# First pair's scores masked in PSUM, rounding on VectorE, later denominators, and six places for masked products

**Profile.** One profiled execution on the slowest core, in us unless ns is written; L12 is line 12 of the kernel. 1 busy time (PEld: TensorE's weight loads), 2 busy tenths in 40 slices (PEclk: granted clock), 3 DMA queues, 4 the chain that ended last, 5 costly groups with the idle time before them and its releaser, 6 DMA issues.

```text
span 453.9 us, 5283 instructions
## 1 busy us (share of the span) xinstructions
PE 411.0 (91%) x1632; PEld 283.1 (62%) x1632; DVE 391.5 (86%) x790; ACT 286.0 (63%) x527; POOL 263.2 (58%) x124
## 2 busy tenths in 40 slices
PE   2889998999879999999999997997779989999895
PEld 2564458446658888888888886774435555565553
DVE  5996687589999999999999999989998588896772
ACT  4217754233989999999999998884633333524220
POOL 0000228400028998899889987686837756667562
PEclk9989999999989999999999999899999999999999
DMA  8723000000068444444546787000179878971003
GB/s 253 307 93 132 2 0 2 0 1 0 1 175 243 186 186 186 194 177 189 205 191 249 283 318 279 4 0 1 48 273 301 304 258 251 386 264 46 0 1 92
DMA packets 26222, 69.02 MB, mean 152 GB/s; under 512 B 2769, under 2 KB 11601, under 8 KB 25426
## 3 DMA queue, kind: packets, MB, share of 16 engines
q1 hardware_dynamic: 21696, 66.56, 40.9%
q10 hardware_dynamic: 4498, 2.12, 1.6%
HBM read 37.21 MB, written 29.36 MB: 147 GB/s over the span
## 4 chain that ended last, share of the span: by engine, by line
DVE 50%; PE 29%; issue 11%; POOL 6%; ACT 2%; DMA 1%; SPq 0%; DVEq 0%; POOLq 0%; ACTq 0%
DVE keys_ps L1195 6%; POOL hid_lo L615 6%; DVE keys_ps L1196 5%; PE keys_ps L1752 5%; PE keys_ps L1603 5%; DVE keys L1199 3%; DVE keys L1198 3%; DVE keys_ps L1187 2%; PE keys_ps L1746 2%; PE keys_ps L1469 2%; DVE swapped L1199 2%; DVE keys L1188 2%; DVE swapped L1198 2%; DVE xn L930 2%; PE keys_ps L1747 2%
## 5 line engine op out<-in xcount | busy, mean ns | idle before, releaser
L592 POOL TENSOR_TENSOR held<-silu,gate 128x1024 f32<-128x1024 f32 x56 | 134.7, 2412 | 23.2 <-ACT gate L807 16.3
L804 ACT ACTIVATE silu<-wide_ps,cols_sb 128x512 f32<-128x512 f32 x128 | 88.1, 688 | 16.0 <-PE wide_ps L1688 9.4
L615 POOL TENSOR_TENSOR hid_lo<-hid,hid_hi 128x1024 fp32r<-128x1024 f32 x30 | 71.1, 2379 | 43.7 <-ACT hid_hi L859 43.7
L807 ACT ACTIVATE gate<-wide_ps,cols_sb 128x512 f32<-128x512 f32 x128 | 88.3, 690 | 1.7 <-PE wide_ps L1688 1.2
L859 ACT ACTIVATE hid_hi<-hid 128x1024 fp32r<-128x1024 f32 x30 | 31.8, 1059 | 71.3 <-DVE hid L1384 65.3
L1384 DVE TENSOR_TENSOR hid<-back,wide_ps 128x1024 f32<-128x1024 f32 x50 | 58.9, 1217 | 10.5 <-issue 8.7
L1752 PE MATMUL keys_ps<-hid,wdown_sb 128*128 128x512 f32 x136 | 63.8, 594 | 3.8 <-DVE hid L1376 2.5
L1686 PE MATMUL wide_ps<-h2hi,wup_hi 128*128 128x512 f32 x128 | 52.4, 409 | 3.1 <-ACT silu L804 2.3
L1687 PE MATMUL wide_ps<-h2hi,wgate_lo 128*128 128x512 f32 x128 | 51.4, 401 | 0.0
L1688 PE MATMUL wide_ps<-h2lo,wup_hi 128*128 128x512 f32 x128 | 51.2, 400 | 0.0
L1688 PE MATMUL wide_ps<-h2lo,wgate_hi 128*128 128x512 f32 x128 | 51.1, 399 | 0.0
(11 more groups left out here) (278 smaller groups left out, 836.5 us busy)
## 6 DMA issues: line engine op xcount, KB each, us to landing
spill<-held SPq DMA_DIRECT2D x52, 512.0 KB, 2.6
back<-spill SPq DMA_DIRECT2D x52, 512.0 KB, 4.7
x_sb<-in_x SPq DMA_DIRECT2D x8, 256.0 KB, 5.3
tabi_sb<-in_tabi SPq DMA_DIRECT2D x1, 2048.0 KB, 10.3
gated<-probt SPq DMA_DIRECT2D x4, 512.0 KB, 7.7
out_y<-res ACTq DMA_DIRECT2D x16, 128.0 KB, 2.0
w_raw<-in_wup SPq DMA_DIRECT2D x1, 1024.0 KB, 4.7
w_raw<-in_wgate SPq DMA_DIRECT2D x1, 1024.0 KB, 7.1
```

Source lines behind the costliest of these rows:

```text
L592: nc.gpsimd.tensor_tensor(product_at(q).rearrange("p s c -> p (s c)"), silu[:, q % 2], gate[:, q % 2], ALU.mult).then_inc(pair_made, 1)
L615: nc.gpsimd.tensor_tensor(hid_lo[:, j % 2], hid_at(q), hid_hi[:, j % 2].bitcast(F32), ALU.subtract).then_inc(low_made, 1)
L804: nc.scalar.activation(silu[:, q % 2, cols], bank[4 + s], ACT.Silu, bias=cols_sb[:, V_UP + k:V_UP + k + 1]).then_inc(silu_ready, 1)
L807: nc.scalar.activation(gate[:, q % 2, cols], bank[6 + s], ACT.Identity, bias=cols_sb[:, V_GATE + k:V_GATE + k + 1]).then_inc(gate_kept, 1)
```

**Starting point.**

| what | value |
|---|---|
| median of 3 runs | 455.06 us (454.8 to 455.8) |
| the profiled execution's own time | 455.71 us |
| its span | 453.9 us |
| busy: PE, DVE, ACT, POOL | 411.0, 391.5, 286.0, 263.2 us |
| the chain that ended last, by engine | DVE 50%, PE 29%, issue 11%, POOL 6%, ACT 2% |
| from 430 to 440 us: PE, DVE, POOL busy | 9.95, 7.60, 6.32 us of 10 |

**Reference program.**

```python
router_scores = softmax(xt @ Wr + br, axis=-1)
order = argsort(-router_scores, axis=0)                       # per expert, over the tokens
group_score = sorted_vals.reshape(Tq, G, En).sum(axis=1)      # G = 64
_, top_flat = top_k(group_score.reshape(-1), Tq * 16)
fs = where(mask, router_scores, 0.0); fs = fs / (fs.sum(-1, keepdims=True) + 1e-6)
up, gate = einsum('td,edh->teh', xt, Wup) + bup, einsum('td,edh->teh', xt, Wgate) + bgate
h = silu(up) * gate * fs[:, :, None]
out = einsum('teh,ehd->td', h, Wdown) + fs @ bdown
```

**Modification.** The search sums and takes minima of absolute values directly from the sorted keys, and its comparisons lie in SBUF. ScalarE takes up's two halves and then the gate of both halves in one instruction; TensorE makes the two halves of up, then those of the gate. Its two copies of the half-sorted keys come one unit later. The scores of the first pair are put into two banks of PSUM during the last units of the first part, and the first two units are masked from there. VectorE rounds the masked scores into `kept` itself. The ring of masked products has six places, that of high parts three; the first split unit is 7, and the denominators are read at units 8 and 11 of a pair in place of 3 and 6.

```diff
+DEPTH = 6
-SPLIT = tuple(q for q in range(5, UNITS) if q % 2 == 1)
+SPLIT = tuple(q for q in range(7, UNITS) if q % 2 == 1)
-SWAP_AFTER = 51
+SWAP_AFTER = 52
+INTO_AFTER = (60, 61)
...
+        def factors_of(n):
+            return keys_ps[:, 2 * CH:4 * CH] if n == 0 else wide_ps[n % 2][:, :]
+        def chunk_bank(c):
+            return bank[2 + c] if c < 2 else bank[4 + c % 4]
         def hid_at(q):
-            return hid[:, (q + 2) % RING]
+            i = (q + 2) % DEPTH
+            return hid[:, i] if i < RING else hid_more[i - RING][:, :, :]
+        def high_at(j):
+            return hid_hi[:, j % 3] if j % 3 < 2 else high_more[:, :, :]
...
# ScalarE, first part
                 for s in range(2):
-                    cols = slice(CH * s, CH * (s + 1))
                     act.wait_ge(up_mm, 2 * q + s + 1)
-                    nc.scalar.activation(silu[:, q % 2, cols], bank[4 + s], ACT.Silu,
+                    nc.scalar.activation(silu[:, q % 2, CH * s:CH * (s + 1)], bank[4 + s], ACT.Silu,
                                          bias=cols_sb[:, V_UP + k:V_UP + k + 1]).then_inc(silu_ready, 1)
-                    act.wait_ge(gate_mm, 2 * q + s + 1)
-                    nc.scalar.activation(gate[:, q % 2, cols], bank[6 + s], ACT.Identity,
-                                         bias=cols_sb[:, V_GATE + k:V_GATE + k + 1]).then_inc(gate_kept, 1)
+                act.wait_ge(gate_mm, q + 1)
+                nc.scalar.activation(gate[:, q % 2], wide_ps[1][:, :], ACT.Identity,
+                                     bias=cols_sb[:, V_GATE + k:V_GATE + k + 1]).then_inc(gate_kept, 1)
...
+                if q in INTO_AFTER:
+                    act.wait_ge(sorted_ready, 1)
+                    act.wait_ge(scores_dup, 64)
+                    into_psum(INTO_AFTER.index(q))
...
# VectorE, search
-            link(v.tensor_reduce(gsum, keys[:, :].rearrange("p (q g) -> p q g", g=G), AX.X, ALU.add))
-            link(v.tensor_scalar(gsum, gsum, sign, None, ALU.mult))
+            link(v.tensor_reduce(gsum, keys[:, :].rearrange("p (q g) -> p q g", g=G), AX.X, ALU.add,
+                                 apply_absolute_value=True))
...
-                positive(r)
-                if r >= 1:
-                    smallest(r - 1)
+                smallest(r)
                 dve.wait_ge(cnt_mm, r + 1)
...
# VectorE, masked products
+                    if q == 2:
+                        dve.wait_ge(gate_mm, UNITS)
-                    if q - RING in SPLIT:
-                        dve.wait_ge(low_made, SPLIT.index(q - RING) + 1)
-                    elif q >= RING:
-                        dve.wait_ge(down_mm, q - RING + 1)
+                    if q - DEPTH in SPLIT:
+                        dve.wait_ge(low_made, SPLIT.index(q - DEPTH) + 1)
+                    elif q >= DEPTH:
+                        dve.wait_ge(down_mm, q - DEPTH + 1)
                     if n == 0 and k < 2:
                         dve.wait_ge(first_made, k + 1)
-                        v.scalar_tensor_tensor(out=flat(hid_at(q)), in0=gated[:, 0:2 * CH], scalar=vth[:, 2:3],
+                        dve.wait_ge(gated_ps, 2)
+                        v.scalar_tensor_tensor(out=flat(hid_at(q)), in0=factors_of(0), scalar=vth[:, 1:2],
                                                in1=flat(hid_at(q)), op0=ALU.is_ge,
                                                op1=ALU.mult).then_inc(hid_ready, 1)
...
-                    dve.wait_ge(kept_hi_ready, 2 * n + 2)
-                    v.tensor_tensor(flat(hid_at(q)), flat(product_in(q)), wide_ps[n % 2][:, :],
-                                    ALU.mult).then_inc(hid_ready, 1)
+                    else:
+                        dve.wait_ge(kept_ready, 2 * n + 2)
+                        v.tensor_tensor(flat(hid_at(q)), flat(product_in(q)), factors_of(n),
+                                        ALU.mult).then_inc(hid_ready, 1)
+                    if n == 0 and k in (3, 4):
+                        keep_high(k - 3)
...
-                    if n in (1, 3) and k == 3:
+                    if n in (1, 3) and k == 8:
                         dve.wait_ge(den_rows, (n + 1) // 2)
                         v.tensor_copy(den_sb[:, :], bank[5][0:NCH, :]).then_inc(den_kept, 1)
-                    if n in (1, 3) and k == 6:
+                    if n in (1, 3) and k == 11:
                         dve.wait_ge(den_turned, (n + 1) // 2)
```

More of the change, by code:

```diff
@@ L251, in build @@
         hid = put(stage(r_table), "hid", [P, RING, 2, CH])
-        stay = [put(stage(r), f"stay{i}", [P, 3, 2, CH]) for i, r in enumerate((r_of, r_yf))]
+        stay, hid_more = [], []
+        for i, r in enumerate((r_of, r_yf)):
+            s = stage(r)
+            stay.append(put(s, f"stay{i}", [P, 3, 2, CH]))
+            hid_more.append(put(s, f"hid_more{i}", [P, 2, CH]))
         s = stage(r_fold)
         stay.append(put(s, "stay2", [P, 2, 2, CH]))
+        cmp = put(list(s), "cmp", [P, RATIO, NG])
         res = put(s, "res", [P, 2, TPC, D])
@@ L276, in build @@
         wdown_lo = put(s, "wdown_lo", [P, KT // 2, D], F32R)
+        high_more = put(s, "high_more", [P, 2, CH], F32R)
         s = stage(r_att)
@@ L298, in build @@
         warm = sb("warm", [P, 1])
-        vth = sb("vth", [P, 3])
+        vth = sb("vth", [P, 2])
         rden = sb("rden", [P, TPC, NCH])
@@ L304, in build @@
         hit, low = bank[1][:, 2 * NG:2 * NG + RATIO], bank[1][:, 3 * NG:3 * NG + 1]
-        cmp = bank[2].rearrange("p (r q) -> p r q", r=RATIO)
+        vth_other = bank[1][:, 5 * NG:5 * NG + 1]
         ident = cst_sb[:, C_ID:C_ID + P]
@@ L399, in build @@
         kept_ready = sem("kept_ready")
+        sorted_ready = sem("sorted_ready")
         half_sorted = sem("half_sorted")
@@ L586, in _ @@
                 pool.wait_ge(silu_ready, 2 * q + 2)
-                pool.wait_ge(gate_kept, 2 * q + 2)
+                pool.wait_ge(gate_kept, q + 1)
                 if q >= RING:
@@ L590, in _ @@
                 if q == SPILLED:
-                    pool.wait_ge(gate_mm, 2 * 3 * KT)
+                    pool.wait_ge(gate_mm, 3 * KT)
                 nc.gpsimd.tensor_tensor(product_at(q).rearrange("p s c -> p (s c)"), silu[:, q % 2], gate[:, q % 2],
@@ L614, in _ @@
                     pool.wait_ge(down_mm, SPLIT[j - 2] + 1)
-                nc.gpsimd.tensor_tensor(hid_lo[:, j % 2], hid_at(q), hid_hi[:, j % 2].bitcast(F32),
+                nc.gpsimd.tensor_tensor(hid_lo[:, j % 2], hid_at(q), high_at(j).bitcast(F32),
                                         ALU.subtract).then_inc(low_made, 1)
@@ L801, in factors, with into_psum @@
                 for s in range(2):
-                    cols = slice(CH * s, CH * (s + 1))
                     act.wait_ge(up_mm, 2 * q + s + 1)
-                    nc.scalar.activation(silu[:, q % 2, cols], bank[4 + s], ACT.Silu,
+                    nc.scalar.activation(silu[:, q % 2, CH * s:CH * (s + 1)], bank[4 + s], ACT.Silu,
                                          bias=cols_sb[:, V_UP + k:V_UP + k + 1]).then_inc(silu_ready, 1)
-                    act.wait_ge(gate_mm, 2 * q + s + 1)
-                    nc.scalar.activation(gate[:, q % 2, cols], bank[6 + s], ACT.Identity,
-                                         bias=cols_sb[:, V_GATE + k:V_GATE + k + 1]).then_inc(gate_kept, 1)
+                act.wait_ge(gate_mm, q + 1)
+                nc.scalar.activation(gate[:, q % 2], wide_ps[1][:, :], ACT.Identity,
+                                     bias=cols_sb[:, V_GATE + k:V_GATE + k + 1]).then_inc(gate_kept, 1)
+            def into_psum(c):
+                if c >= 4:
+                    act.wait_ge(hid_ready, KT * (c // 2 - 1))
+                    act.wait_ge(kept_lo_ready, c - 3)
+                nc.scalar.copy(chunk_bank(c), gated[:, CH * c:CH * (c + 1)]).then_inc(gated_ps, 1)
             for q in range(UNITS):
@@ L815, in _ @@
                     nc.scalar.copy(swapped[E:P, HT // 2:], keys_ps[0:E, HT // 2:]).then_inc(swapped_act, 1)
+                if q in INTO_AFTER:
+                    act.wait_ge(sorted_ready, 1)
+                    act.wait_ge(scores_dup, 64)
+                    into_psum(INTO_AFTER.index(q))
                 if q in ROUND_AFTER:
                     round_input(2 + ROUND_AFTER.index(q))
-            act.wait_ge(gate_mm, 2 * UNITS)
+            act.wait_ge(gate_mm, UNITS)
             act.wait_ge(silu_ready, 2 * UNITS)
-            act.wait_ge(gate_kept, 2 * UNITS)
+            act.wait_ge(gate_kept, UNITS)
             ov = out.rearrange("b (c j p) d -> (b c) p j d", j=TPC, p=P)
[L824 to L835, removed]
             def evict(n, s):
@@ L856, in round_high @@
                     act.wait_ge(pair_made, UNITS)
[L857 to L861, removed]
+                if j >= 3:
+                    act.wait_ge(down_mm, SPLIT[j - 3] + 1)
+                nc.scalar.activation(high_at(j), hid_at(SPLIT[j]), ACT.Copy).then_inc(high_made, 1)
+            for c in range(2, 4):
```

(99 more changed lines are left out.)

**Outcome.** Change in run time: -1.1%.

The changed kernel took 450.07 us (median of 4 runs, 449.26 to 451.25) against 455.43 us before; the ratio is 0.9891 (95% interval 0.9873 to 0.9908), so it is faster by about 1.1%. The two profiled executions have spans of 453.9 and 449.4 us.

| moment | before, us | after, us | the stretch up to it, after less before |
|---|---|---|---|
| VectorE reads the first count's answer | 303.46 | 307.27 | +3.81 |
| first masked product starts | 323.70 | 325.71 | -1.80 |
| third masked product starts | 330.34 | 330.12 | -2.23 |
| TensorE starts unit 10 of the down product | 348.04 | 350.83 | +3.01 |
| last pair's first half is taken out of PSUM | 447.85 | 443.36 | -7.28 |

What follows compares the result with a forecast made beforehand. Bounds: TensorE's up/gate products beside VectorE's sort to about 303 us, then VectorE's search, then a four-engine pipeline. 1 + 2 + 2.2 + 0.7 - 1 + 4 = about 9 us off 455: 446 us, between 440 and 452.

Steps and rivals of the forecast that it cites:

- 1 us gain at the first count, since ScalarE's 1.55 us wait vanishes: First part's end: copying half-sorted keys one unit later should remove ScalarE's 1.55 us wait, 1 us of it gained.
- strongest way to the other side: First part: wide gate eviction frees both banks late, losing 0.2 us in each of 60 units, 12 us, to about 458.
- 0.25 us a round in the search, 2 us: Threshold search: sign copy leaves each of eight rounds, but count latency shows again; 0.25 us a round, 2 us gained.
- The first two masked products 2.2 us shorter: First two masked products: with one operand in PSUM, about 2.4 us instead of 4.59 us together, 2.2 us less.
- The third unit saves 0.73 us: Third unit of masked products: it stops waiting for ScalarE's rounded copy, 0.73 us gained.
- About 1 us given back by VectorE's rounding and the first split unit: After the first products: VectorE's added rounding and the first split unit's chain of about 5 us lose perhaps 1 us.
- 4 us of the 8.3 us of waiting for denominators: Later part: reads five units later and six places free VectorE's 6.1 and 2.2 us waits; 4 us gained at the end.

**Why the prediction was right in direction and range, and too large in size.**

The prediction was 446 us (440 to 452), about 9 us off; 450.07 us was measured, 5.4 us off. The main cause of the gain: in the second part VectorE's masked products keep far enough ahead that TensorE no longer starves, because the denominators are read five units later and the ring has six places. The stretch from unit 10 to the last eviction fell from 99.8 to 92.5 us. With the reads put back early the kernel took 456.3 us, with four places 460.5 us, with both 460.2 us: the later reads give 6.2 us, but only with six places. Both undone is 2.3 us worse in this stretch than the kernel before (102.1 us for 99.8), and what makes that is not shown. Against this stands the gate's one wide eviction, which cost 4.0 us: with the gate in two halves and all else as changed, the kernel took 446.05 us, or 446.99 us with the changed order of products kept. The sizes below of the search, the operand in PSUM and the roundings are read from the two traces; no run undid one of these alone.

- **1 us gain at the first count, since ScalarE's 1.55 us wait vanishes.** This step failed. The first count's answer came 3.8 us later. The wide eviction starts when both halves of the gate are made, takes 1.12 us and frees both banks at its end, while TensorE wants them 1.4 us after it finished the last gate, half a unit of matmuls later. With what lies between, that was 0.07 us too long in each unit: 2.87 us in place of 2.80, some 4 us over 60 units. The prediction had named this as its strongest way to the other side, at 0.2 us a unit and 12 us in all; the mechanism was there, at a third of the size. VectorE's 5.1 us wait for the copies of the half-sorted keys was mostly how the delay showed: with the copies one unit earlier the wait fell by 3.6 us and the kernel by 0.8 us (449.31 us; 1.4 us in the traces, counted from GpSimd's first product). From GpSimd's first product to the first answer it took 167.17 us before, 169.84 after, and 165.63 and 165.77 with the gate in halves in the two orders: without the wide eviction a gain of 1.4 to 1.5 us would have been there.
- **0.25 us a round in the search, 2 us.** Near in size, but in part by luck: from the first answer to the first masked product it took 18.44 us in place of 20.24, 1.80 us less. The rounds went from 2.69 to 2.54 us, since the count's latency showed again, as 0.16 us of waiting in each; from the first answer to the last this gave 1.07 us. The other 0.73 us lie behind the last answer (1.76 us for 2.49), where the prediction had counted nothing: the last group minimum (0.42 us) is now taken ahead of that answer, and the closing minimum of two 128x1 columns took 0.15 us in place of 0.62.
- **The first two masked products 2.2 us shorter.** Right in size: 2.48 us for 4.59. But it was not two SBUF inputs alone that made them slow: before, the first took 1.28 us, while GpSimd stood idle, and the second 3.39 us, beside a GpSimd product and GpSimd's split of the down weights, which took 3.38 us; after, each took 1.28 us and the split 2.38 us. The Trainium skill, "GPSIMD Engine Reference", section "1. Specifications", says that GpSimd's SBUF interfaces are shared with VectorE and that instructions with two SBUF inputs contend for them; these numbers agree with that, though no run here took this sharing by itself.
- **The third unit saves 0.73 us.** Only 0.25 us: VectorE waited 0.48 us behind its own masking of the two banks.
- **About 1 us given back by VectorE's rounding and the first split unit.** Under-sized: 3.0 us from the third product to unit 10. Two roundings, 0.6 us each from start to start, delay the first split unit's masked product. Its chain over ScalarE and GpSimd then left TensorE idle for 3.38 us, and the unit behind ran at the lower clock, 3.46 us in place of 1.88.
- **4 us of the 8.3 us of waiting for denominators.** Under-sized: 7.3 us. The prediction took half because TensorE looked nearly full, with 9.95 us busy of 10 from 430 to 440 us. Not every slice was like that: from 360 to 370 us and from 420 to 430 us, around the reads, it was 8.63 and 8.64 us. Busy time also hides waits, since a matmul's record (0.40 us) overlaps the next one's (0.23 us later): TensorE's weight loads waited 11.8 us for GpSimd's low parts from 345 to 447 us. What TensorE could do is read from its period, 3.1 us for two units, which before did not hold at and behind the first pair of reads (5.1 us from unit 20 to 22, 4.3 us from 28 to 30). That 7.3 us is close to VectorE's 8.3 us is no rule: with the reads put back early and six places VectorE stood 13.3 us at them, and the stretch was 5.3 us longer.

So the sum of about 9 us held a gain of 1 that came out as a loss of 3.8 (1.1 of it by chance), an under-sized loss (1 for 3.0) and an under-sized gain (4 for 7.3). The errors partly cancelled, so it is in part luck that the time lies within the range.

**What to carry to other kernels.**

When one engine reads back what another makes later in a ring, place the read about a ring's length behind, and ask both sides: too early and the leader stands, too late for the ring's depth and the follower stands. Depth and place are one choice; here late reads alone gave nothing that can be told, six places alone 3.9 us and both 10.1 us, against a kernel with early reads and four places. Joining two evictions saves the evicting engine time, but where that engine isn't the limit it can hold both banks long enough to stall the one that is: 0.07 us a unit, 4 us in all. And a mean can hide two cases: two masked products of 4.59 us together were one of 1.28 us and one of 3.39 us that ran beside GpSimd.

**What the runs showed of the hardware that was not expected.**

One idle stretch of TensorE can cost more than its length. Its timeline after, at the first split unit, and then the busy times and the granted clock (the column behind the last busy time) in short stretches:

```profile
343.63 0.47 PE L1770 MATMUL keys_ps<-hid_hi,wdown_hi 128*128 128x512 f32 x1 [3.38 <-POOL hid_lo L637]
...
345.21 3.46 PE L1776 MATMUL keys_ps<-hid_more,wdown_sb 128*128 128x512 f32 x4
```

```profile
340.00:344.00 4.00, 0.62 (x3) 0.36 (x3) 4.00 (x5) 2.04 (x2) 2.88 (x2) 1.00 0.75 249
344.00:346.00 2.00, 2.00 (x7) 1.26 (x6) 2.00 (x3) 0.90 (x1) 1.84 (x1) 0.74 0.96 324
346.00:348.00 2.00, 2.00 (x5) 0.91 (x3) 1.99 (x2) 0.16 (x1) 1.76 (x1) 0.50 0.98 385
348.00:350.00 2.00, 2.00 (x8) 1.32 (x8) 1.24 (x2) 1.06 (x1) 0.59 (x1) 0.91 1.02 401
```

TensorE idled for 3.38 us, and from 346 to 348 us, some 2 us after it had started again, the granted clock was 0.50, the 1.2 GHz level; a plain unit took 3.46 us in place of 1.88. Before, the idle time at this place was split into pieces of 1.66 us at most, and the clock stayed at 1.00. Elsewhere in the kernel before a shorter stretch did it too: behind 2.28 us of idle TensorE, up to 283.30 us, the granted clock was 0.50 from 285 to 287 us. The same kind of thing sets the start of the first part, by chance: its first matmuls lay 0.43 us apart, until 134.0 us in the profiled execution before and until beyond 135.9 us in the one after, though both had begun within 0.2 us, and this is 1.14 us in the comparison of the two traces. GpSimd's first product, which hangs on it, began between 136.53 and 137.85 us in four runs that are alike up to there. The Trainium skill, "TensorE: Matmul & The Clock Gate", "Part 1: The HAM clock gate", says that the clock is gated by how busy the array has been lately; the rows agree.

VectorE and GpSimd held each other up by whole instructions where VectorE read two inputs from SBUF. VectorE's timeline before, and GpSimd's:

```profile
323.04 0.62 DVE L1333 TENSOR_TENSOR vth<-vth 128x1 f32<-128x1 f32 x1
323.70 1.28 DVE L1376 SCALAR_TENSOR_TENSOR hid<-gated,vth,hid 128x1024 f32<-128x1024 f32 x1
324.90 3.39 DVE L1376 SCALAR_TENSOR_TENSOR hid<-gated,vth,hid 128x1024 f32<-128x1024 f32 x1
```

```profile
321.24 2.41 POOL L592 TENSOR_TENSOR held<-silu,gate 128x1024 f32<-128x1024 f32 x1
324.78 2.42 POOL L592 TENSOR_TENSOR held<-silu,gate 128x1024 f32<-128x1024 f32 x1 [1.14 <-ACT silu L804]
327.16 3.38 POOL L608 TENSOR_TENSOR wdown_lo<-wdown_sb,wdown_hi 128x1024 fp32r<-128x1024 f32 x1
```

The minimum of two 128x1 columns ends as GpSimd's product does, at 323.66 and 323.65 us. The first masked product starts while GpSimd is idle and takes 1.28 us. The second starts 0.1 us after GpSimd's next product and ends 1.1 us after that one's end; GpSimd's split, which starts meanwhile, takes 1.0 us more than the 2.38 us it took after. After, with one of the inputs in PSUM, the minimum took 0.15 us and the first masked product 1.28 us, both beside a GpSimd product (324.86 to 327.26 us).
